# Four graph layers on 50000 nodes: the first two layers computed on edge rows, with pointers scattered into key-value rows and five gather or scatter passes in place of eight up to the end of round one

## The chip, the cores and the metric

The kernel runs on one core of a Trainium2 chip. Its engines are TensorE (PE), VectorE (DVE), ScalarE (ACT), GpSimd (POOL) and SyncE (SP), each with its own instruction queue that it works off in order; semaphores tie the queues together. 16 DMA engines move data between HBM and the core's memory. The metric is the device time of one execution in microseconds (us), and less is better.

## The reference

Four layers of a graph network work on x, 50000 nodes by 96 float32, and 50000 edges (src, dst) sorted by dst. Each layer normalises x per row, takes the positive part and adds its own result to x:

```python
h = jnp.maximum(_layernorm(x), 0.0); x = x + attention(h)   # layer 0
h = jnp.maximum(_layernorm(x), 0.0); x = x + gated(h)       # layer 1
h = jnp.maximum(_layernorm(x), 0.0); x = x + rounds(h)      # layer 2
h = jnp.maximum(_layernorm(x), 0.0); x = x + conv(h)        # layer 3
```

Layer 0, per edge: score = exp(clip(sum over a head of K[src] * Q[dst] * E / sqrt(12))), with 8 heads and E a linear map of 96 edge attributes; it sums V[src] * score and score by dst and divides the one by the other. Layer 1, per edge: the row [h[src], 32 attributes] passes two small networks with gelu, a message and a gate, and the products are summed by dst; then, per node, `update = gelu([h, sums] @ uW1 + ub1) @ uW2 + ub2`, a second layernorm of h + update with weights ln_g and ln_b, and the addition to x. Layer 2: sixteen rounds of h = 0.9 * A h + 0.1 * h0, where A sums by dst with degree factors and has self loops. Layer 3: one more such sum of x @ W, with edge weights.

## The kernel before

The 50000 edges lie as 128 partitions (P) of 392 columns (CH); a batch is J = 8 columns of all partitions, so a pass has NB = 49 batches of 1024 edges or nodes. Tiles of a batch have K = 4 buffers. Since the edges are sorted by dst, sums by dst are a running scan along a partition: `S` is the sum so far from the left, started anew at each new dst by a mask (`scan_s`), and `F` is the sum of what belongs to the first dst of a partition, which the partition before completes.

Access by an index is done by POOL with indirect DMAs, one per column of 128 rows: 8 per batch, 392 in a pass. The table `row_e` tells for each edge where the value of its source lies; the slots of edges follow behind the rows of nodes in tables such as `y_t`.

The program is a chain of stages with a barrier (`retire`) between them. In the order of the kernel before, with the index passes of each in brackets: **n0** normalises x by nodes, makes K, V, Q and stores them [1 pass: a scatter of 16-byte records into `info_t`]; a short stage of degrees; **e0**, the edges of layer 0 [2 gathers, `kv_t` by src and `q_t` by dst]; **n1** divides the sums, adds them to x, normalises [1 gather of the sums `agg0_t`]; **e1**, the messages of layer 1 [1 gather, `rec_t`]; **n2**, the update of layer 1 with two layernorms [1 gather of the sums]; **r0**, the first round of layer 2, beside which all nodes are carried through layer 3 as nodes without incoming edges [2 gathers, `y_t` and `yx_t`]; then fourteen more **rounds**, the **last** one with the preparation of layer 3, and layer 3's edges, which the change does not touch.

Within most stages `skewed(eng, (lag, step), ...)` writes the program of each engine: in tick u the engine runs, in the order of this list, each step for batch u - lag. An engine's queue is in order, so a step that waits holds back all steps that stand behind it in the list. The order of the work around the change is this list alone, one for each engine and stage. The helper `ln_stats` (bn_stats and bn_aggr on DVE) gives mean and variance, `ln_root` the square root on ACT, `ln_scale` reciprocal and offset on DVE, and `ln_norm` eight activations on ACT, one per column. Roots and gelus use different function tables of ACT, so a stage with both loads a table twice per tick.

Of the kernel before, what the change touches and what calls it, by code (L numbers as in the profile page):

```python
# [36 lines left out]
TR = D + 1  # L49
# [113 lines left out]
def program(nc, x, src, dst, edge_attr_32, edge_attr_96, edge_weight,  # L163
# [26 lines left out]
    with outer:  # L190
# [43 lines left out]
        def slots_of(table, first, b):  # L234

            return table[first:first + SLOTS, :].rearrange("(p j) d -> p j d", p=P)[:, bass.ds(b * J, J), :]

# [70 lines left out]
        ptr_n = sb("ptr_n", [P, CH], F32, nodes)  # L308
        ptr_i = sb("ptr_i", [P, CH], I32, nodes)
        kc_n = sb("kc_n", [P, CH, 5], F32, nodes)  # L310
        iroot = sb("iroot", [P, CH], F32, nodes)
# [32 lines left out]
        def gather_slots(act, n, h, index, s_idx, s_free, per):  # L344

            s_free.wait(act, h, per * n)
            A.copy(idx_s[:, h, :], cols(index, 2 * n + h)).then_inc(s_idx[h], 1)
# [25 lines left out]
        with ExitStack() as ph:  # L373
# [11 lines left out]
            aux_i = sb("aux_i", [P, 1], I32, ph)  # L385
            aux_f = sb("aux_f", [P, 1], F32, ph)
# [10 lines left out]
            seg = sb("seg", [P, CH, 4], F32, ph)  # L397
            seg_i = sb("seg_i", [P, CH], I32, ph)
            none = sb("none", [P, CH, 4], F32, ph)
            p_first = ps("p_first", [P, P], ph)  # L400
            p_carry = ps("p_carry", [P, 2], ph)
            s_pad, s_in, s_tail, s_init = sem("padding_set"), sem("edges_loaded"), sem("tails_written"), sem("info_set")
# [3 lines left out]
            s_none = sem("none_ready")  # L406

            with nc.Block() as block:
                @block.sync
                def _(sp):  # L410
# [13 lines left out]
                    for t in (agg0_t, agg1_t):  # L424
                        sp.dma_start(t[ZROW:ZROW + 1, :], zeros[0:1, 0:t.shape[1]]).then_inc(s_tail, 16)
                    sp.wait_ge(s_none, 2)
                    sp.dma_start(info_t.rearrange("(p j) d -> p j d", p=P), none[:]).then_inc(s_init, 16)
                    sp.wait_ge(s_tail, 16 * 11)
                    sp.wait_ge(s_init, 16)
# [3 lines left out]
                def _(pool):  # L433
# [10 lines left out]
                    G.iota(aux_i[:], [[1, 1]], base=AUX, channel_multiplier=1).then_inc(s_iota, 1)  # L444
# [11 lines left out]

                @block.vector
                def _(dve):
# [8 lines left out]
                    own.do(V.memset(none[:], 0.0))  # L467
                    V.memset(none[:, :, 0:1], float(ZROW)).then_inc(s_none, 2)
# [3 lines left out]
                    dve.wait_ge(s_iota, 8)  # L472
# [4 lines left out]
                    own.add(V.tensor_copy(last_f[:], last_i[:]))  # L477
                    own.do(V.tensor_copy(aux_f[:], aux_i[:]))
# [19 lines left out]
                    own.do(V.tensor_scalar(tmp[:], row_f[:], -1.0, aux_f[:], ALU.mult, ALU.add))  # L498
                    own.do(V.tensor_tensor(tmp[:], tmp[:], fm[:], ALU.mult))
                    own.add(V.tensor_tensor(seg[:, :, 0], tmp[:], row_f[:], ALU.add))  # L500
                    own.add(V.tensor_copy(seg[:, :, 1], cnt[:]))
                    own.do(V.tensor_copy(seg[:, :, 2], wsum[:]))
                    own.do(V.tensor_scalar(tmp[:], slot_f[:], -1.0, last_f[:], ALU.mult, ALU.add))
                    own.do(V.tensor_tensor(tmp[:], tmp[:], fm[:], ALU.mult))
                    own.do(V.tensor_tensor(seg[:, :, 3], tmp[:], slot_f[:], ALU.add))
                    own.do(V.tensor_tensor(nxt_f[:], dst_f[:], nxt_f[:], ALU.is_equal))
                    own.do(V.scalar_tensor_tensor(out=tmp[:], in0=nxt_f[:], scalar=float(2 * NONE), in1=dst_f[:],
                                                  op0=ALU.mult, op1=ALU.add))
                    own.add(V.tensor_copy(seg_i[:], tmp[:]))
# [19 lines left out]


            with ExitStack() as p0:
                xs = sb("n0_x", [P, K, J, D], F32, p0)
                hh = sb("n0_h", [P, K, J, D], F32, p0)
                hT = sb("n0_hT", [D + 1, K, 2, 4 * P], F32, p0)
                kvq = sb("n0_kvq", [P, K, J, 3 * D], F32, p0)
                st = sb("n0_st", [P, K, J, 6], F32, p0)
                mv = sb("n0_mv", [P, K, J, 2], F32, p0)
                rn = sb("n0_rn", [P, K, 3, J], F32, p0)
                seg_s = sb("seg_s", [P, K, J, 4], F32, p0)
                tp = [ps(f"n0_tp{g}", [P, 4 * P], p0) for g in range(2)]  # L540
                ob = [ps(f"n0_ob{k}", [P, 3 * D], p0) for k in range(4)]
                s_x, s_st, s_sc = quad("n0_x_in"), quad("n0_stored"), s_stream[0]
                s_mv, s_sd, s_rn, s_h, s_tp, s_tc, s_om, s_ocd, s_oca, s_sl, s_one = map(sem, (
                    "n0_stats", "n0_root", "n0_scale", "n0_h_ready", "n0_tp_full", "n0_tp_copied", "n0_ob_full",
                    "n0_even_copied", "n0_odd_copied", "n0_slots", "n0_ones"))
                s_own1, s_own2 = sem("n0_vector_stats"), sem("n0_vector_scale")

                with nc.Block() as block:
                    @block.sync
                    def _(sp):  # L550
                        def load(b, n, h):
# [1436 lines left out]
```

## Time and profile before

| | us |
|---|---|
| median of 3 runs | 12978.8 (12978.31 to 12985.79) |
| the profiled execution, its time | 12985.27 |
| its span in the trace | 12983.5 |
| POOL busy | 9573.8 (74%) |
| DVE, PE, ACT busy | 6380.8, 6298.3, 3398.5 |
| stages n0 to r0 (31.3 to 4305.8) | 4274.5 |
| from the first instruction of the rounds (4305.8) to the end | 8677.7 |

The mean granted clock of TensorE is 0.712 of full speed. The shares are averages over stages that have different limits, so the trace has to be read stage by stage: the windows below are cut at the first instruction of each stage. Within a stage a pattern repeats 49 times, and the length of one repetition shows which engine sets it.

### The profile page before, as it was taken

Reading aid. Unit: us, or ns where it says so; the run is one execution under the profiler, and the core shown is the slowest. Engines: PE = TensorE matmul, PEld = TensorE weight load, DVE = VectorE, ACT = ScalarE, POOL = GpSimd, SP = SyncE. Lnnn points to the kernel's source line nnn. Section 1 sums busy time; section 2 is a strip of 40 time slices with the busy share of each in tenths; the row PEclk is TensorE's granted clock in tenths of the full one; section 3 lists DMA queues with packets and bytes.
Section 4 is the critical chain, followed back from the end, with each engine's and each line's share of the span. In section 5 each row is a group of like instructions: output and inputs, shape, how many; then the busy total and the mean of one; then the engine's idle time right before and its main releaser. Section 6 shows DMA issues by size and latency. Waiting matters only on the chain. (4 is left out here: it accounts for less than half of the span.)

```text
span 12983.5 us, 128218 instructions
## 1 busy us (share of the span) xinstructions
PE 6298.3 (49%) x17986; PEld 3720.4 (29%) x17986; DVE 6380.8 (49%) x22965; ACT 3398.5 (26%) x12470; POOL 9573.8 (74%) x9820
## 2 busy tenths in 40 slices
PE   6522203876222455555555565555565555575000
PEld 4322102654222233333333233233332333343000
DVE  4344454588666444444444444444444444476444
ACT  5300133478222122222222222222222222265000
POOL 6677777765777777777777777777777777776777
PEclk8655556987555678777787777777777777787555
DMA  5433354378666444444444444444444444465221
GB/s 147 127 99 99 101 149 111 91 200 245 186 186 183 147 145 117 116 113 117 113 118 114 114 117 114 115 117 113 114 117 115 113 117 116 119 216 169 66 66 55
DMA packets 1006628, 1653.50 MB, mean 127 GB/s; under 512 B 471984, under 2 KB 539118, under 8 KB 1006447
## 3 DMA queue, kind: packets, MB, share of 16 engines
q1 hardware_dynamic: 680223, 1153.80, 26.5%
q0 software_dynamic: 326224, 497.99, 18.3%
q14 instruction: 154, 1.26, 0.0%
q8 instruction: 27, 0.44, 0.0%
HBM read 1015.55 MB, written 643.04 MB: 128 GB/s over the span
## 5 line engine op out<-in xcount | busy, mean ns | idle before, releaser
L352 POOL DMA_INDIRECT r_g<-y_t,idx_s x5768 | 5518.8, 957 | 1913.7 <-issue 1793.8
L1520 DVE SCALAR_TENSOR_TENSOR F<-r_g,scan_s,F 128x96 f32<-128x96 f32 x5488 | 1770.1, 323 | 3988.7 <-DMA r_g<-y_t,idx_s 3095.1
L1620 PE MATMUL r_pu<-r_S,ident 128*128 128x384 f32 x2688 | 1717.8, 786 | 2824.4 <-DVE r_S L1522 2824.4
L1648 ACT ACTIVATE H<-r_pu,kc_e 128x96 f32 (+1 forms) x5474 | 1344.3, 356 | 5538.8 <-PE r_pu L1620 5498.3
L1522 DVE SCALAR_TENSOR_TENSOR r_S<-r_S,scan_s,r_g 128x96 f32<-128x96 f32 x5488 | 1720.5, 313 | 0.0
L1620 PEld LDWEIGHTS r_pu<-r_S,ident 128*128 128x128 f32 x2688 | 671.4, 275 | 3569.0 <-DVE r_S L1522 3239.7
L1602 PE MATMUL r_pu<-H,ident 128*128 (+2 forms) x2744 | 1532.3, 650 | 90.4 <-DMA r_c<-c_t 84.4
L1603 PE MATMUL r_pu<-r_c,ident 128*128 128x384 f32 (+1 forms) x2744 | 1352.3, 580 | 0.0
L1602 PEld LDWEIGHTS r_pu<-H,ident 128*128 128x128 f32 x2744 | 775.2, 283 | 764.3 <-issue 654.2
L352 POOL DMA_INDIRECT n_ag<-agg_t,idx_s x784 | 800.5, 1021 | 256.9 <-issue 228.8
L1603 PEld LDWEIGHTS r_pu<-r_c,ident 128*128 128x128 f32 x2744 | 668.8, 244 | 562.6 <-issue 365.0
L1373 PE MATMUL d_po<-w,d_hT 96*128 96x96 f32 x784 | 181.0, 425 | 747.4 <-ACT d_hT L1404 747.4
L1900 POOL DMA_INDIRECT out<-e_o,e_out_s x393 | 446.0, 1135 | 119.7 <-issue 119.7
L1911 PE MATMUL e_pc<-e_S,B 128*128 128x96 f32 x2 | 0.7, 476 | 1054.5 <-DVE e_o L1955 1054.5
L352 POOL DMA_INDIRECT e_g<-z_t,idx_s x392 | 383.9, 979 | 173.2 <-issue 119.2
L762 PE MATMUL e_eo<-w_e,e_eaT 97*128 97x96 f32 x784 | 182.7, 428 | 674.0 <-ACT e_eaT L783 674.0
L1353 POOL DMA_INDIRECT r_yx<-yx_t,r_dst_s x392 | 421.5, 1075 | 119.4 <-issue 119.4
L352 POOL DMA_INDIRECT l_g<-y_t,idx_s x392 | 377.9, 964 | 130.9 <-issue 117.4
L573 POOL DMA_INDIRECT info_t<-seg_s,idx_s x392 | 381.3, 973 | 120.1 <-issue 117.3
L352 POOL DMA_INDIRECT e_kv<-kv_t,idx_s x392 | 375.5, 958 | 119.2 <-issue 119.2
L352 POOL DMA_INDIRECT e_x<-rec_t,idx_s x392 | 373.7, 953 | 119.3 <-issue 119.0
L742 POOL DMA_INDIRECT e_q<-q_t,dst_s x392 | 369.8, 943 | 119.5 <-issue 112.5
(294 smaller groups left out, 9920.4 us busy)
## 6 DMA issues: line engine op xcount, KB each, us to landing
r_c<-c_t SPq DMA_DIRECT2D x686, 384.0 KB
y_t<-H SPq DMA_DIRECT2D x672, 384.0 KB
r_g<-y_t,idx_s POOLq DMA_INDIRECT x5880
yx_t<-n_yx SPq DMA_DIRECT2D x49, 788.0 KB
d_yx<-yx_t SPq DMA_DIRECT2D x49, 788.0 KB, 5.2
kv_t<-n_kvq SPq DMA_DIRECT2D x49, 768.0 KB, 4.0
y_t<-n_yx SPq DMA_DIRECT2D x98, 384.0 KB
n_x<-in_x SPq DMA_DIRECT2D x98, 336.0 KB
```

Source lines behind the costliest of these rows:

```text
L352: G.indirect_dma_start(out=to(j), out_offset=None, in_=table, in_offset=bass.IndirectOffsetOnAxis(ap=idx_s[:, h, j:j + 1], axis=0)).then_i ...
L573: G.indirect_dma_start(out=info_t, out_offset=bass.IndirectOffsetOnAxis(ap=idx_s[:, h, j:j + 1], axis=0), in_=seg_s[:, h, j, :], in_offset ...
L742: G.indirect_dma_start(out=gq[:, h, j, :], out_offset=None, in_=q_t, in_offset=bass.IndirectOffsetOnAxis(ap=dst_s[:, h, j:j + 1], axis=0)) ...
L762: last = T.matmul(eo[g][:, j, :], eaT[:, h, g, j * P:(j + 1) * P], w_e[:], start=True, stop=True)
L1353: G.indirect_dma_start(out=yx[:, h, j, :], out_offset=None, in_=yx_t, in_offset=bass.IndirectOffsetOnAxis(ap=dst_s[:, h, j:j + 1], axis=0) ...
L1520: own.add(V.scalar_tensor_tensor(out=F[:, 0:D], in0=g[:, j, :], scalar=scan_s[:, h, j, 1:2], in1=F[:, 0:D], op0=ALU.mult, op1=ALU.add))
L1522: last = V.scalar_tensor_tensor(out=S[:, h % 2, j, :], in0=before, scalar=scan_s[:, h, j, 0:1], in1=g[:, j, :], op0=ALU.mult, op1=ALU.add)
L1602: T.matmul(to, ident[:], cols(H, b)[:, c, :], start=True, stop=False)
L1603: T.matmul(to, ident[:], cs[:, h % 2, c, :], start=False, stop=False)
L1620: last = T.matmul(pu[h % 2][g][:], ident[:], S[:, h % 2, 4 * g:4 * g + 4, :], start=False, stop=True)
L1648: last = A.activation(v[:, j, :], pu[h % 2][j // 4][:, j % 4, :], ACT.Copy, scale=k[:, j, 0:1])
L1900: G.indirect_dma_start(out=out, out_offset=bass.IndirectOffsetOnAxis(ap=dst_s[:, h, j:j + 1], axis=0), in_=ot[:, h, j, :], in_offset=None, ...
```

## The change

The two first layers are computed on edge rows. Each edge slot holds what belongs to its destination, and one row at the end of a run of equal dst is the node's; nodes without incoming edges are done apart, by nodes, where no sums are needed. The degree stage becomes part of the setup. Stages and index passes afterwards:

- **n0** normalises two sets of 8 rows per batch, the nodes' own rows and the rows of x at the destinations, gathered by `dst_i` [1 gather]; K and V come from the own rows, Q from the destinations'. It also stores x at the destinations (`xd_t`), h and h turned.
- **d1** (new) runs layer 1's update without any sum for all nodes (hidden layer, two layernorms, stores of `x2n_t` and of two copies of `y_t`), and the product of Q and the edge term E. Its index pass scatters an 8-byte pointer into the head of each key-value row [1 scatter]; rows of `kv_t` are now 194 wide, 2 for the pointer.
- **e0** gathers the key-value row with its pointer [1 gather], takes scores, scans (`S` only), divides, adds to x, normalises, turns and stores: what e0, n1 and the first part of n2 did. The pointers make `row_e`.
- **e1** gathers h by `row_e` [1 gather] and runs messages, scan, update and both layernorms in one tick, over twelve lags.
- **r0** gathers `y_t` alone [1 gather]; the edge's own value is read in order from the slots. Start term and value move from DVE to ACT, the additions to PE.

`F` is dropped in e0 and e1; the sum of the first dst is read back by one gather at the end. The diff, cut to the lists of steps and the new pieces that the working speaks of:

```diff
-                        skewed(dve, (0, slots), (1, scale), (3, copy), (0, stats))
-                        skewed(act, (1, norm), (3, copy), (2, turned), (0, lambda b, n, h: ln_root(
+                    skewed(act, (-2, slots), (1, norm), (3, copy), (2, turned), (0, lambda b, n, h: ln_root(
+                    skewed(dve, (1, scale), (3, copy), (0, stats))
...
+                    def step(b, n, h):
+                        after(pool, s_sl, 2 * b + 2)
+                        pool.sem_inc(s_turn_p)
+                        for j in range(J):
+                            G.indirect_dma_start(
+                                out=kv_t.rearrange("r (a w) -> (r a) w", w=WP),
...
+                    skewed(pe, (2, outer_layer), (2, edge_product), (1, hidden), (1, turn))
+                    skewed(act, (-2, slots), (3, norm), (5, norm2), (1, gelu), (1, turned),
+                           (2, lambda b, n, h: ln_root(act, b, mv[:, h], rn[:, h], s_mv, s_sd)),
+                           (4, lambda b, n, h: ln_root(act, b, mv2[:, h], rn2[:, h], s_mv2, s_sd2)))
+                    skewed(dve, (3, scale), (5, scale2), (2, add), (4, update), (2, weigh))
...
-                    skewed(dve, (2, scale), (1, add))
+                    skewed(dve, (3, scale), (1, edges_only(scores)), (2, update), total=NX)
...
-                    skewed(pe, (3, hidden(0)), (4, message(0)), (3, hidden(1)), (4, message(1)), (2, turn))
-                    skewed(act, (-2, slots), (3, gelus(0)), (4, tanh(0)), (3, gelus(1)), (4, tanh(1)), (2, keep),
-                           (2, turned), (2, masks))
+                    skewed(pe, (7, outer_layer(0)), (2, edges_only(turn(0))), (6, hidden_update),
+                           (3, edges_only(hidden(0))), (4, edges_only(message(0))), (7, outer_layer(1)),
+                           (2, edges_only(turn(1))), (5, turn_sums), (3, edges_only(hidden(1))),
+                           (4, edges_only(message(1))), (4, edges_only(carry)), total=NX)
+                    skewed(act, (-2, edges_only(slots)), (2, edges_only(turned(0))), (6, gelu),
+                           (3, edges_only(gelus(0))), (4, edges_only(tanh(0))), (8, norm), (2, edges_only(turned(1))),
+                           (3, edges_only(gelus(1))), (5, sums_turned), (4, edges_only(tanh(1))), (10, norm2),
+                           (3, edges_only(masks)),
...
-                    skewed(pe, (0, product), (-1, turn))
-                    skewed(act, (-2, slots), (1, keep), (-2, norm), (-1, turned),
-                    skewed(dve, (-2, scale), (0, finish), (-3, add), (1, begin), (1, value))
+                    skewed(pe, (0, product), (-1, turn), (1, start), (1, add))
+                    skewed(act, (-2, slots), (0, copy), (1, value), (0, begin), (-2, norm), (-1, turned),
+                    skewed(dve, (-2, scale), (-3, add), (1, sums), (0, finish))
```

In r0, one tick of ACT stood so (`d_h` is layer 3's normalised row, `d_hT` its turned form, `d_rn` the root, `r_yx` the second gather's row):

```order
694 L1390 COPY scan_s<-scan 128x24
695 L1394 COPY kc_e<-r_yx 128x40
696 L341 ACTIVATE d_h<-d_x,d_rn 128x96 x8
697 L1404 COPY d_hT<-d_tp 96x512 x2
698 L328 ACTIVATE d_rn<-d_mv,eps 128x8
```

and stands now so, with `r_y` the round's value, `r_pu` its sum in PSUM, and `r_c` the start term:

```order
1118 L1616 COPY scan_s<-scan 128x24
1119 L1649 COPY d_z<-d_po 128x384 x2
1120 L1630 ACTIVATE r_y<-r_pu,kc_e 128x96 x8
1121 L1623 ACTIVATE r_c<-r_yo,kc_e 128x96 x8
1122 L339 ACTIVATE d_h<-d_x,d_rn 128x96 x8
1123 L1642 COPY d_hT<-d_tp 96x512 x2
1124 L326 ACTIVATE d_rn<-d_mv,eps 128x8
```

Value and start term now stand on ACT, ahead of the normalisation, the turned copies and the root. On DVE, the end of a tick and the begin of the next were these rows:

```order
1242 L1441 TENSOR_TENSOR r_y<-r_S,r_b 128x768
1243 L1443 TENSOR_TENSOR r_y<-r_y,kc_e 128x768
1244 L333 RECIPROCAL d_rn<-d_rn 128x8
1245 L334 SCALAR_TENSOR_TENSOR d_rn<-d_mv,d_rn 128x8
1246 L1464 COPY d_z<-d_po 128x384 x2
1247 L1468 TENSOR_TENSOR d_o<-d_z,d_x 128x768
1248 L1470 TENSOR_TENSOR d_o<-d_o,r_all 128x768
1249 L1448 TENSOR_TENSOR d_x<-d_yx 128x768
1250 L318 BN_STATS d_st<-d_x 128x6 x8
1251 L323 BN_AGGR d_mv<-d_st 128x2 x8
1252 L1428 TENSOR_TENSOR r_c<-r_yx,kc_e 128x768
```

and are now these, with the scan (`r_S`) right behind the statistics:

```order
1369 L361 SCALAR_TENSOR_TENSOR F<-r_g,scan_s,F 128x96
1370 L1684 TENSOR_TENSOR d_x<-d_x,r_all 128x768
1371 L1688 TENSOR_TENSOR d_o<-d_z,d_x 128x768
1372 L331 RECIPROCAL d_rn<-d_rn 128x8
1373 L332 SCALAR_TENSOR_TENSOR d_rn<-d_mv,d_rn 128x8
1374 L1671 TENSOR_TENSOR d_x<-d_x,d_y 128x768
1375 L316 BN_STATS d_st<-d_x 128x6 x8
1376 L321 BN_AGGR d_mv<-d_st 128x2 x8
1377 L359 SCALAR_TENSOR_TENSOR r_S<-r_S,scan_s,r_g 128x96
1378 L361 SCALAR_TENSOR_TENSOR F<-r_g,scan_s,F 128x96
```

The two products of start term and value have left DVE, and the reciprocal with the next batch's statistics now stands ahead of the scan. In e1, the part of an ACT tick from one turned copy on was:

```order
319 L1017 COPY e_xT<-e_tp 128x512
...
325 L1023 ACTIVATE e_mT<-e_pm,c_m 96x512
326 L1025 ACTIVATE e_gT<-e_pg,c_g 96x512
327 L1032 ACTIVATE e_gate<-e_po 128x4
328 L1023 ACTIVATE e_mT<-e_pm,c_m 96x512
329 L1025 ACTIVATE e_gT<-e_pg,c_g 96x512
330 L1032 ACTIVATE e_gate<-e_po 128x4
```

and is now, while the pipeline fills and only the first of the two normalisations has begun:

```order
676 L1329 COPY e_xT<-e_tp 128x512
677 L1359 ACT_TABLE_LOAD
678 L1359 ACTIVATE e_uT<-e_pu,c_u 96x512 x2
679 L1336 ACTIVATE e_mT<-e_pm,c_m 96x512
680 L1338 ACTIVATE e_gT<-e_pg,c_g 96x512
681 L1345 ACTIVATE e_gate<-e_po 128x4
682 L339 ACTIVATE e_ln<-e_h,e_rn 128x96 x8
683 L1329 COPY e_xT<-e_tp 128x512
684 L1336 ACTIVATE e_mT<-e_pm,c_m 96x512
685 L1338 ACTIVATE e_gT<-e_pg,c_g 96x512
686 L1353 COPY e_aT<-e_pu 96x512 x2
689 L326 ACT_TABLE_LOAD
```

The update's gelu, its normalisation, the turned sums and the two table loads now stand between the two halves of the messages.

## Rows read from the trace of the kernel before

**Rows 1.** Windows by stage: start:end, length, busy us (instructions) of PE, PEld, DVE, ACT, POOL, clock, DMA share, GB/s.
```profile
31.30:548.00 516.70, 336.94 (x1176) 230.44 (x1176) 214.72 (x1176) 281.24 (x736) 384.82 (x393) 0.80 0.53 151
...
566.00:1569.00 1003.00, 278.14 (x1178) 242.48 (x1178) 454.70 (x1277) 83.47 (x295) 747.14 (x785) 0.50 0.36 98
1569.00:2117.00 548.00, 0.00 (x0) 0.00 (x0) 298.77 (x1275) 174.39 (x544) 411.56 (x393) 0.50 0.56 144
2117.00:2665.00 548.00, 448.69 (x2378) 312.42 (x2378) 292.10 (x987) 216.34 (x543) 395.23 (x411) 0.87 0.37 88
2665.00:3220.00 555.00, 429.61 (x1936) 275.55 (x1936) 492.39 (x2250) 503.25 (x1166) 376.15 (x377) 0.82 0.85 239
3220.00:4305.80 1085.80, 264.40 (x1178) 240.54 (x1178) 702.69 (x2121) 230.17 (x736) 810.77 (x785) 0.51 0.60 181
```

**Rows 2.** Timeline of POOL in r0: start, us, engine, line, instruction, [idle before <-releaser].
```profile
3650.56 0.94 POOL L352 DMA_INDIRECT r_g<-y_t,idx_s  x1 [0.30 <-issue]
```

**Rows 3.** Timeline of ACT in n0: one normalisation and two turned copies.
```profile
305.07 2.97 ACT L341 ACTIVATE n_h<-n_x,n_rn 128x96 f32<-128x96 f32 x8 [0.61 <-DVE n_rn L334]
...
310.57 1.07 ACT L623 COPY n_hT<-n_tp 96x512 f32<-96x512 f32 x2
```

**Rows 4.** DMA view of the rounds, 5000 to 11000 us: queues' shares, gathers.
```profile
q1 hardware_dynamic: 171648, 459.94, 21.9%
q0 software_dynamic: 149502, 229.94, 19.1%
...
r_g<-y_t,idx_s POOLq DMA_INDIRECT x4672
```

**Rows 5.** Timeline of ACT in n2: one tick, gelu to gelu.
```profile
3145.78 1.26 ACT L1172 ACTIVATE n_uT<-n_pu,c_u 96x512 f32<-96x512 f32 x2
...
3155.23 1.28 ACT L1172 ACT_TABLE_LOAD   x1
3156.53 1.26 ACT L1172 ACTIVATE n_uT<-n_pu,c_u 96x512 f32<-96x512 f32 x2
```

**Rows 6.** Timeline of DVE in e0: from the scores to the scan.
```profile
1011.00 0.98 DVE L799 TENSOR_TENSOR e_q<-e_q,e_kv 128x768 f32<-128x768 f32 x1 [9.70 <-DMA e_q<-q_t,dst_s]
1012.01 1.02 DVE L802 TENSOR_TENSOR e_q<-e_q,e_eo 128x384 f32<-128x384 f32 x2
...
1016.36 0.33 DVE L361 SCALAR_TENSOR_TENSOR e_S<-e_S,scan_s,e_g 128x104 f32<-128x104 f32 x1 [0.19 <-DVE e_g L811]
...
1016.96 0.33 DVE L361 SCALAR_TENSOR_TENSOR e_S<-e_S,scan_s,e_g 128x104 f32<-128x104 f32 x1
```

**Rows 7.** Timeline of DVE in n1: division, addition, statistics, scale.
```profile
1851.56 0.42 DVE L874 TENSOR_SCALAR n_rz<-n_ag 128x64 f32<-128x64 f32 x1 [3.84 <-DMA n_ag<-agg_t,idx_s]
...
1853.81 0.96 DVE L883 TENSOR_TENSOR n_x<-n_x,n_ag 128x768 f32<-128x768 f32 x1
...
1856.98 0.93 DVE L889 TENSOR_TENSOR n_xb<-n_x,r_all 128x768 f32<-128x768 f32 x1
...
1858.06 0.17 DVE L334 SCALAR_TENSOR_TENSOR n_rn<-n_mv,n_rn 128x8 f32<-128x8 f32 x1
```

**Rows 8.** Timeline of DVE in r0: the scan's first operation and what follows it.
```profile
3634.42 0.31 DVE L361 SCALAR_TENSOR_TENSOR r_S<-r_S,scan_s,r_g 128x96 f32<-128x96 f32 x1
...
3639.13 0.96 DVE L1441 TENSOR_TENSOR r_y<-r_S,r_b 128x768 f32<-128x768 f32 x1
...
3641.09 0.20 DVE L333 RECIPROCAL d_rn<-d_rn 128x8 f32<-128x8 f32 x1
```

**Rows 9.** Timeline of DVE in the rounds: the last operation of a scan.
```profile
8007.14 0.31 DVE L1522 SCALAR_TENSOR_TENSOR r_S<-r_S,scan_s,r_g 128x96 f32<-128x96 f32 x1
```

**Rows 10.** Timeline of ACT in the rounds: the value of the same batch.
```profile
8009.70 1.96 ACT L1648 ACTIVATE H<-r_pu,kc_e 128x96 f32 x8 [7.73 <-PE r_pu L1620]
```

**Rows 11.** Timeline of ACT in r0: the root.
```profile
3636.14 0.30 ACT L328 ACTIVATE d_rn<-d_mv,eps 128x8 f32<-128x8 f32 x1
```

**Rows 12.** The page's costliest groups: count, then busy us, mean ns, idle before.
```profile
L1620 PE MATMUL r_pu<-r_S,ident 128*128 128x384 f32 x2688 | 1717.8, 786 | 2824.4 <-DVE r_S L1522 2824.4
```

More of the change, by code:

```diff
@@ L497, in _ @@
                                                    op0=ALU.mult, op1=ALU.add))
[L498 to L502, printed above, removed]
+                    own.add(V.reduce_sum(seen[:, 0:1], fm[:], AX))
@@ new lines, in _ @@
+                    own.add(V.scalar_tensor_tensor(out=dg[:, CH:CH + 1], in0=seen[:, 0:1], scalar=1.0,
+                                                   in1=carry[:, 0:1], op0=ALU.add, op1=ALU.add))
+                    own.do(V.scalar_tensor_tensor(out=wd[:, CH:CH + 1], in0=seen[:, 1:2], scalar=1.0,
+                                                  in1=carry[:, 1:2], op0=ALU.add, op1=ALU.add))
+                    own.add(V.tensor_copy(idx_f[:], at_f[:]))
+                    V.tensor_scalar(root[:], wd[:], 1e-30, None, ALU.max).then_inc(s_r, 1)
@@ L506, in _ @@
+                    dve.wait_ge(s_q, 2)
+                    own.do(V.reciprocal(iroot[:], kc_e[:, :, 2]))
+                    own.add(V.tensor_scalar(kc_e[:, :, 4], iroot[:], 1.0 - ALPHA, None, ALU.mult))
+                    own.do(V.reciprocal(root[:], root[:]))
+                    own.do(V.tensor_tensor(kc_e[:, :, 3], wd[:], root[:], ALU.mult))
                     own.do(V.tensor_tensor(nxt_f[:], dst_f[:], nxt_f[:], ALU.is_equal))
@@ L1152, in outer_layer, with edge_product @@
+                    def edge_product(b, n, h):
+                        for g in range(2):
+                            after(pe, s_tc, 2 * b + 1 + g)
+                            after(pe, s_qe, 2 * b - 1 + g)
+                            for j in range(4):
+                                last = T.matmul(eo[g][:, j, :], eaT[:, h % 2, g, j * P:(j + 1) * P], w_e[:],
+                                                start=True, stop=True)
+                            last.then_inc(s_eo, 1)
                     def outer_layer(b, n, h):
@@ L1164, in slots, with turned @@
                     def slots(b, n, h):
[L1165 to L1166 removed]
+                        s_sc.wait(act, h, 16 * J * n)
+                        A.copy(idx_s[:, h, :], cols(seg_i, b)).then_inc(s_sl, 1)
+                        A.copy(seg_s[:, h], cols(seg, b)).then_inc(s_sl, 1)
+                    def turned(b, n, h):
+                        after(act, s_eo, 2 * b - 2)
+                        for g in range(2):
+                            after(act, s_te, 2 * b + 1 + g)
+                            A.copy(eaT[0:D, h % 2, g, :], te[g][0:D, :]).then_inc(s_tc, 1)
                     def gelu(b, n, h):
@@ L1425, in begin @@
-                    def begin(b, n, h):
-                        after(dve, s_kc, b + 1)
-                        dve.wait_ge(s_cx[h], 32 * n)
-                        V.tensor_tensor(cs[:, h], yx[:, h, :, 0:D], wide(kc_e, b, 1), ALU.mult).then_inc(s_ck, 1)
-                        after(dve, s_ck, b + 1)
-                        ownb.step(b)
-                        ownb.add(V.tensor_tensor(bt[:, h % 2], cs[:, h], yx[:, h, :, 0:D], ALU.add))
-                        ownb.end()
-                    def value(b, n, h):
+                    first.do(V.memset(F[:], 0.0))
```

1504 lines of the change are left out of this document (839 added, 665 removed).

## The prediction

> **What bounds the kernel now.** I read the table of stages first [rows 1]: seven stages run one after the other, each 49 batches of 8 columns, and the diff touches all of them up to 4305.8 us. The 8677.7 us behind that are the same code in both kernels, so I take them as unchanged. In the table the reader is to compare the length of a stage with each engine's busy time: POOL is the fullest engine in the stages of edge rows and of round one (747 of 1003 us, 811 of 1086), ACT and DVE are in the node update (503 and 492 of 555), PE in the messages (449 of 548). Then I looked at one gather [rows 2]: 0.94 us busy and 0.30 us idle ahead of it which nothing in the profile releases, so 8 gathers cost 8 x 1.25 = 10.0 us per batch however idle the other engines are. One pass of 49 batches is then about 490 us plus filling and draining; that is what a stage with one pass lasts now (517 to 555), and two passes are what e0 and r0 last (1003, 1086). Three of eight passes vanish, which at first sight gives back three times some 530 us. But the work of the lost stages is moved into those that remain, so for each stage I ask which engine's list, or which ring of lists, is now longer than 10 us.
>
> **Setup and n0.** The degree stage (548 to 566) goes into the setup: n0 starts at 31.3 + 18 = 49. Per batch n0 now normalises own rows and destination rows: 16 scaled activations on ACT, 2 x 2.97 = 5.9 us [rows 3]; four 96x512 copies out of PSUM at 0.53 [rows 3] make 2.1; four of 128x384, for which I find no row and take somewhat less, 0.47, make 1.9; indices 0.1, root 0.3, and 0.6 from root to norm [rows 3]. That is 10.9, and with hand-overs to PE, two PSUM buffers for four turns, 11.5. POOL needs 10.0, so it hides. DMA: per batch five transfers of 384 KB at 18.0 engine-us, worked out from the rounds (21.9% of 16 x 6000 us over 584 batches of two each [rows 4]), a double one at 36, and 8 gathers at 3.9 (19.1% over 4672 [rows 4]): 157 engine-us over 16 engines, 9.8 us at a full share. ACT decides: 49 x 11.5 + 40 = 603 (bounds 10.6, POOL with drains, and 13, the transfers at a share of 0.75).
>
> **d1, node update without messages, with the edge product.** This is n2's ACT list with one pair of copies more and without its 128x40 copy. n2's tick is 10.75 us from gelu to gelu [rows 5], nearly all of it busy; two copies add 1.07 [rows 3] and a second small copy 0.1: 11.9. POOL now scatters (n0's scatters run at 517/49 = 10.5 per batch), hidden. DMA is the tight one: n2 uses 0.85 x 555 x 16 / 49 = 154 engine-us per batch [rows 1]; d1 drops the gather (31), the 788-KB store (37), and two loads (36), and adds six transfers at 18, one more store of 384-byte pieces (18 to 26) and 8-byte scatters: 178 to 190, which at n2's average share of 0.85 is 13.1 to 14.0, at a full share 11.1 to 11.9. I take 12.8, near ACT's 11.9 since n2 kept its tick of 10.75 with the same kind of transfers: 49 x 12.8 + 56 = 683 (bounds 11.9 and 15). Where a scatter's 8 bytes per packet cost more than n0's now do, it is DMA time, inside these bounds.
>
> **e0, now with n1's work and one scan.** DVE's list: scores, 5.36 from the first product to the first scan [rows 6], less the product with E, 1.05, which moved to d1: 4.3, of which 0.3 is a wait for exp that the later lag hides, so 4.0. The scan keeps S and drops F: 8 operations between 0.33 (back to back) and 0.60 (S and F together), taken as 0.37 because a dependent operation follows at 0.03 (1011.98 to 1012.01) [rows 6]: 3.0. n1's chain from Z to scale: 1851.56 to 1858.23 = 6.7 [rows 7]. Sum 13.5 with the notches; POOL's 10.0 and ACT's 5.5 hide. 49 x 13.5 + 45 = 706 (bounds 13 and 14.5). It replaces e0's 1003 and n1's 548 [rows 1].
>
> **e1, messages and update in one tick.** ACT's list: n2's 10.75 [rows 5] plus the two edge turns (1.07), four gelus (2.5), the two turns of sums (1.06, which n2 had on another engine) and two tanh (0.3): 15.6. The two table loads stay: from load to gelu 1.30 us [rows 5]. The Trainium skill ("ScalarE: Activation LUTs", What ACT_TABLE_LOAD costs) says that each switch costs a load of about 1283 ns and a drain of about 1380 ns; by that rule d1 and e1 would each have a tick 2.76 us longer, some 270 us together, an estimate from that page. The row speaks against it: the load is 1.28 and the gelu starts 0.02 behind it. PE: old messages 448.7 x 0.87 / 49 = 8.0 us at full clock, old update 429.6 x 0.82 / 49 = 7.2 [rows 1], less eight transposes which are now loaded turned: 14.2 to 15.2. So PE at the full clock lies just under ACT, and I worked through both lists: each product that ACT needs is issued two or more steps ahead of it, so the tick is ACT's plus bubbles, 16.4. x 50 + 75 = 895 (bounds 15.6, ACT alone, and 19.5, each engine waiting in turn). It replaces 548 + 555.
>
> **r0, round one without the second pass.** Each engine is light: POOL 10.0, DVE 10.0, ACT 9.7. But the lists close a ring. In a tick DVE runs scale, add, sums, finish; ACT runs copy, value, begin, norm, turned, root. Scale waits for the root at the end of ACT's tick before; sums stands behind scale and add on DVE; value waits for PE's add, which waits for sums; begin, norm, turned and root stand behind value on ACT. So one turn costs: scale 0.35 and add with its statistics 3.2 [rows 7], the scan pairs 3634.42 to 3639.13 = 4.7 [rows 8], sum to value across PE 8007.45 to 8009.70 = 2.25 [rows 9, 10], value 1.9 [rows 10], begin (8 from SBUF with one scale, between value's 1.9 and norm's 2.97) 2.4, norm 2.9 and turned 1.05 [rows 3], root 0.35 with its step to DVE [rows 11]: 19.1. That the order of a list does matter is seen now: DVE's reciprocal starts at 3641.09 although its root was done at 3636.44, behind the scans [rows 8, 11]. At PE's lower clock (0.51 in r0 now) PE itself would be late: ahead of the sum stand its 264.4 / 49 = 5.4 us of now [rows 1] and four start products, 0.79 each on the mean of the rounds [rows 12], which run above this clock, so taken as 1.2: 10.2 in place of DVE's 8.25, and 0.7 more for the sum itself, so the turn is about 21.8. I take 19.6: 24 + 48 x 19.6 + 20 = 985 (bounds 17.5 and 23). Before: 1086.
>
> **The sum** against the profiled execution: 49 + 603 + 683 + 706 + 895 + 985 = 3921 against 4305.8, 385 less. 12985.3 - 385 = 12600; the median of the runs lies 6.5 lower, so 12594. Differences within 0.2% (26 us) count as no change: that is about what a measurement of this kernel can tell.
>
> **Rivals.**
> *(a) r0 runs at its fullest engine.* If the ring is looser than I read it, r0 takes 49 x 10.8 + 40 = 570, 415 less, and the total is 12180. The Trainium skill ("Perfetto Trace Analysis", Identifying the Most-Contended Engine) names the engine with the highest occupancy as the bottleneck; by that, r0 would be POOL's. For it: the rounds run at POOL's pace, though with one value and no norm in the list. Against: the semaphores. Chance 8%.
> *(b) Every pass at POOL's pace:* five times 545 + 49 = 2774, total about 11450. It needs DVE's 13.5 and ACT's 15.6 to be wrong. 3%.
> *(c) DMA binds n0 and d1* at a share of 0.75: 13.1 and 15.5 per batch, (1.6 + 2.7) x 49 = 210 more, total 12805. For it: n0's share is now 0.53 and the transfers grow threefold; against: n2 moved 239 GB/s with a tick that ACT sets [rows 1, 5]. 15%.
> *(d) Slower: PE at its lower level in e1.* The granted clock is 0.50 in e0 and 0.51 in r0 now, where PE is 28% and 24% busy, and 0.87 and 0.82 in the messages and update, at 82% and 77% [rows 1]. Should the new e1 hold PE at 1.2 GHz, its 14.7 us become 29.4: 13.0 x 50 = 650 more, and r0 at its 21.8 gives 110 more: total 13355. It decides, past the gain, from an e1 tick of 16.4 + (385 - 110) / 50 = 21.9 us, a clock of 0.67. Against: PE is 88% busy in that tick, more than in either old stage. 5%.
>
> **How the numbers follow.** Forecast 68%, 12450 to 12740 by the stage bounds (they are independent, so not all at one end); (c) 15, (a) 8, (d) 5, (b) 3, and 1 for a mishap elsewhere. The range of 12400 to 12830 leaves out (a), (b), (d) and the last. Faster: the forecast, (c), (a), (b), less 2 for the tails, 92%; same 2%; slower 6%.
>
> **What would show it.** Stage starts in the new profile: n0 49, d1 about 650, e0 1335, e1 2040, r0 2935, rounds 3920. In r0 POOL should idle some 9 us per batch, waiting for sums, and ACT's value should wait for PE's add while DVE's scale waits for ACT's root; in e1 ACT should be over 90% busy at a granted clock above 0.85; in e0 DVE over 90%; in d1 DMA's share over 0.9. A POOL that is 80% busy in r0 would prove (a), e1 with a clock under 0.67 would prove (d).

## The result, and the profile after

The changed kernel takes 12315.2 us (median of 8 runs, 12311.8 to 12322.6) against 12982.0 for the kernel before (8 runs): a ratio of 0.9486, 95% interval 0.9476 to 0.9497, or 667 us less. It is faster, as forecast, but by 1.7 times as much as the 385 us of the sum, and below the range of 12400 to 12830.

The profiled execution took 12305.12 us, with a span of 12303.4. Its windows, cut at the first instruction of each stage, answer to [rows 1]; in order setup, n0, d1, e0, e1, r0 and the untouched rest, with busy us of PE, PEld, DVE, ACT, POOL, then clock, DMA share and GB/s:

```profile
0.00:42.10 42.10, 1.39 (x4) 1.00 (x4) 32.39 (x70) 2.60 (x4) 2.70 (x13) 1.00 0.16 38
42.10:614.40 572.30, 402.19 (x2352) 384.20 (x2352) 262.98 (x1765) 477.59 (x1275) 377.02 (x393) 0.83 0.79 270
614.40:1242.00 627.60, 475.18 (x2156) 364.71 (x2156) 458.23 (x2107) 553.91 (x1272) 420.40 (x394) 0.68 1.02 277
1242.00:1919.30 677.30, 97.35 (x402) 72.93 (x402) 599.94 (x2089) 362.47 (x843) 406.31 (x393) 0.50 0.71 233
1919.30:2727.00 807.70, 720.97 (x3954) 493.43 (x3954) 586.82 (x2692) 729.21 (x1688) 378.27 (x396) 0.94 0.65 177
2727.00:3641.50 914.50, 503.77 (x1766) 373.36 (x1766) 469.77 (x1821) 452.25 (x1520) 402.87 (x392) 0.69 0.53 170
3641.50:12303.40 8661.90, 4539.96 (x10136) 2422.96 (x10136) 3889.44 (x13810) 1906.98 (x8448) 6440.07 (x6665) 0.75 0.41 118
```

Where the time went, stage by stage (e1 and r0 overlap by 19 us at their seam; ticks are the means between equal instructions of first and last batch, e1's is that of its middle):

| | predicted us | measured us | predicted tick | measured tick |
|---|---|---|---|---|
| setup | 49 | 42 | | |
| n0 | 603 | 572 | 11.5 | 10.9 |
| d1 | 683 | 628 | 12.8 | 11.95 |
| e0 | 706 | 677 | 13.5 | 12.95 |
| e1 | 895 | 808 | 16.4 | 14.6 |
| r0 | 985 | 914 | 19.6 | 17.8 |
| rounds to the end | 8678 | 8662 | | |

None of the five stages is an exception: each came out shorter, by 4 to 10%. In none of them does POOL set the pace; it is busy for 377 to 420 us of each.

r0's ring is there. One turn in the changed kernel, from one value on ACT to the next (ACT timeline):

```profile
3209.91 1.96 ACT L1630 ACTIVATE r_y<-r_pu,kc_e 128x96 f32<-128x96 f32 x8 [6.54 <-PE r_pu L1589]
3211.71 2.25 ACT L1623 ACTIVATE r_c<-r_yo,kc_e 128x96 f32<-128x96 f32 x8
3213.83 2.98 ACT L339 ACTIVATE d_h<-d_x,d_rn 128x96 f32<-128x96 f32 x8
3216.69 1.07 ACT L1642 COPY d_hT<-d_tp 96x512 f32<-96x512 f32 x2
3217.64 0.33 ACT L326 ACTIVATE d_rn<-d_mv,eps 128x8 f32<-128x8 f32 x1
...
3228.30 1.96 ACT L1630 ACTIVATE r_y<-r_pu,kc_e 128x96 f32<-128x96 f32 x8 [6.72 <-PE r_pu L1589]
```

DVE in the same stretch (timeline), from the scan's first operation (on S) and its last (on F) to the next turn's:

```profile
3203.49 0.29 DVE L359 SCALAR_TENSOR_TENSOR r_S<-r_S,scan_s,r_g 128x96 f32<-128x96 f32 x1
...
3207.79 0.31 DVE L361 SCALAR_TENSOR_TENSOR F<-r_g,scan_s,F 128x96 f32<-128x96 f32 x1
...
3218.07 0.20 DVE L331 RECIPROCAL d_rn<-d_rn 128x8 f32<-128x8 f32 x1 [7.73 <-ACT d_rn L326]
...
3221.49 0.29 DVE L359 SCALAR_TENSOR_TENSOR r_S<-r_S,scan_s,r_g 128x96 f32<-128x96 f32 x1
```

POOL there (timeline), the last gather of a batch and the first of the next; [rows 2] had 0.30 between any two:

```profile
3210.37 0.94 POOL L350 DMA_INDIRECT r_g<-y_t,idx_s  x1 [0.30 <-issue]
3218.94 1.24 POOL L350 DMA_INDIRECT r_g<-y_t,idx_s  x1 [7.62 <-ACT idx_s L345]
```

PE there (timeline), its sum:

```profile
3208.16 1.56 PE L1589 MATMUL r_pu<-r_S,ident 128*128 128x384 f32 x4 [0.68 <-DVE F L361]
```

Each engine idles 6.5 to 7.7 us at one place of a turn (PE 7.62 ahead of the product that needs ACT's turned copy), and the waits name each other: ACT's value waits for PE's sum, PE's sum for DVE's scan, DVE's reciprocal for ACT's root, POOL's next gather for ACT's indices. The members are root 0.43, scale and add 3.4, scan 4.6 (to the end of its last operation, 3208.10), PE 1.8, value 1.8, begin 2.1, norm 2.9, turned 0.95: 18.0, as from scan to scan (3203.49 to 3221.49). PE's 1.8 answers to the 2.25 of [rows 9, 10]. The semaphore that PE waits for is raised by F, although the sum needs S alone, whose last operation ended 0.2 us earlier.

In e1, one tick of ACT (timeline), which is 99.6% busy there; it answers to [rows 5]:

```profile
2301.24 0.49 ACT L326 ACTIVATE e_rn<-e_mv,eps 128x8 f32<-128x8 f32 x2
2301.64 0.18 ACT L345 COPY idx_s<-row_e 128x8 int32 x1
2301.72 0.57 ACT L1329 COPY e_xT<-e_tp 128x512 f32<-128x512 f32 x1
2302.32 1.28 ACT L1359 ACT_TABLE_LOAD   x1
2303.61 1.26 ACT L1359 ACTIVATE e_uT<-e_pu,c_u 96x512 f32<-96x512 f32 x2
2304.77 0.68 ACT L1336 ACTIVATE e_mT<-e_pm,c_m 96x512 f32<-96x512 f32 x1
...
2315.86 0.49 ACT L326 ACTIVATE e_rn<-e_mv,eps 128x8 f32<-128x8 f32 x2
```

14.62 us from root to root, without one wait. Two columns matter: the start times advance by 0.57 to 0.60 per gelu and copy, while the column of durations says 0.68 and up to 1.26 for two, since each of these activations begins about 0.1 us before the one ahead of it ends (a table load does not).

### The profile page after: what moved, and what is told of

Read it like the earlier page. It is cut to its first block and busy times, and to the rows that moved or that the text cites. A ratio compares the mean times of both kernels' runs of the same rounds, so it can differ in the third digit from the quotient of the medians.

```text
span 12303.4 us, 139876 instructions
## 1 busy us (share of the span) xinstructions
PE 6740.8 (55%) x20770; PEld 4112.6 (33%) x20770; DVE 6299.6 (51%) x24353; ACT 4485.0 (36%) x15047; POOL 8427.6 (68%) x8645
## 5 line engine op out<-in xcount | busy, mean ns | idle before, releaser
L350 POOL DMA_INDIRECT e_kv<-kv_t,idx_s x392 | 405.2, 1034 | 282.7 <-issue 135.6
L350 POOL DMA_INDIRECT e_x<-h_t,idx_s x392 | 372.1, 949 | 282.0 <-PE e_tp L1256 169.5
L792 POOL DMA_INDIRECT kv_t<-seg_s,idx_s x392 | 416.9, 1063 | 129.4 <-issue 115.4
L350 POOL DMA_INDIRECT n_x<-in_x,idx_s x392 | 370.2, 944 | 149.6 <-issue 130.0
L1014 PE MATMUL e_tp<-ident,e_h 128*96 128x128 f32 x400 | 96.8, 423 | 603.3 <-ACT e_hT L1055 522.6
L2159 DVE TENSOR_TENSOR e_g<-e_g,scan_s 128x768 f32<-128x768 f32 x49 | 47.7, 974 | 559.6 <-DMA e_g<-z_t,idx_s 559.6
```

Source lines behind the costliest of these rows:

```text
L350: G.indirect_dma_start(out=to(j), out_offset=None, in_=table, in_offset=bass.IndirectOffsetOnAxis(ap=idx_s[:, h, j:j + 1], axis=0)).then_i ...
L792: G.indirect_dma_start(out=kv_t.rearrange("r (a w) -> (r a) w", w=WP), out_offset=bass.IndirectOffsetOnAxis(ap=idx_s[:, h, j:j + 1], axis= ...
L1014: last = T.transpose(tp[g][0:D, j * P:(j + 1) * P], hh[:, h, 4 * g + j, :], ident[:])
L2159: own.do(V.tensor_tensor(g_[:, h], g_[:, h], scan_s[:, h, :, 2:3].to_broadcast([P, J, D]), ALU.mult))
```

## The experiments

Kernels of one group ran on one chip, beside the kernel before; chips differ by up to 0.5% (before: 13048, 12994, 12999), nearly all of it in the rounds, so verdicts go by the ratio and by the stage in each profile. In the diffs, lines that are left out are marked by "...". "r0" below is from the first root of layer 3 to the first index copy of the rounds: 895 us in the changed kernel (2746.1 to 3641.5); e1 is from its first index copy to that root, 827.

**1. The ring in r0: value and begin behind the root.**

```diff
-                    skewed(act, (-2, slots), (0, copy), (1, value), (0, begin), (-2, norm), (-1, turned),
-                           (-3, lambda b, n, h: ln_root(act, b, mv[:, h], rn[:, h], s_mv, s_sd)))
+                    skewed(act, (-2, slots), (0, copy), (-2, norm), (-1, turned),
+                           (-3, lambda b, n, h: ln_root(act, b, mv[:, h], rn[:, h], s_mv, s_sd)), (1, value), (0, begin))
```

> Changed kernel with one list of r0 reordered: on ACT, value and begin go behind norm, turned and root. Nothing is added or taken away. Theory (ring): r0's tick of 17.9 us is a ring root, scale, add, sums, PE's add, value, begin, norm, turned, root in which each engine waits for the next; with value and begin last, the root no longer stands behind the sums of the same tick, the ring then spans two ticks, and the tick falls to the fullest engine, 10.0 to 11.5 us: r0 from 914 to about 590 us (560 to 640), the whole to about 11990. Rival 1 (TensorE's lower level): PE's own work, 6.9 us at full clock, is 13.8 at 1.2 GHz; if it is what the tick waits for, r0 falls to no less than 715, the whole to about 12115. Rival 2 (the gathers or DMA set r0): no change, within 20 us of 12315.

Measured: ratio 0.9197 (0.9184 to 0.9209). r0 took 526.7 us (2744.9 to 3271.6), 369 less; in ACT's timeline the wait for value is 1.2 to 1.4 in place of 6.5, and the tick 10.4 here, 10.2 on the mean:

```profile
3006.06 1.96 ACT L1630 ACTIVATE r_y<-r_pu,kc_e 128x96 f32<-128x96 f32 x8 [1.18 <-PE r_pu L1589]
...
3016.46 1.96 ACT L1630 ACTIVATE r_y<-r_pu,kc_e 128x96 f32<-128x96 f32 x8 [1.39 <-PE r_pu L1589]
```

POOL's gather (timeline) now follows at its own pace over the seam of two batches:

```profile
3010.29 0.94 POOL L350 DMA_INDIRECT r_g<-y_t,idx_s  x1 [0.30 <-ACT idx_s L345]
3011.54 1.02 POOL L350 DMA_INDIRECT r_g<-y_t,idx_s  x1 [0.30 <-issue]
```

Nothing but the order of seven steps changed, so the ring was the cause and neither rival holds. By the stage's whole window it is 914 less 369, some 546 us, below the expected 560 to 640 too: POOL sets the tick now, for between 2850 and 3200 us it is busy for 267 of 350 us and the rest is the 0.30 us ahead of each of 274 gathers. The granted clock is 0.87 in this stage and DMA's share 0.88, both higher than in the changed kernel.

**2. Half of it: begin alone behind the root.**

```diff
-                    skewed(act, (-2, slots), (0, copy), (1, value), (0, begin), (-2, norm), (-1, turned),
-                           (-3, lambda b, n, h: ln_root(act, b, mv[:, h], rn[:, h], s_mv, s_sd)))
+                    skewed(act, (-2, slots), (0, copy), (1, value), (-2, norm), (-1, turned),
+                           (-3, lambda b, n, h: ln_root(act, b, mv[:, h], rn[:, h], s_mv, s_sd)), (0, begin))
```

> Changed kernel, in r0 only begin (eight activations that make the start term, 2.12 us from start to start) is moved behind the root on ACT; value stays ahead of norm. Theory (ring): one member of the ring is taken out, so the tick shortens by just that member, 17.9 - 2.1 = 15.8 us, r0 by about 100 us (914 to 812), the whole to 12213. Rival (an engine or a transfer sets the tick): ACT's work is the same and it is half idle, so nothing changes, within 15 us of 12315.

Measured: ratio 0.9399 (0.9385 to 0.9413); r0 793.4 us (2746.5 to 3539.9), 102 less, just the member that left the ring (2.1 x 49). ACT's work was the same. For this member the ring's arithmetic holds to about a microsecond.

**3. e1 without table loads.**

```diff
-                           (7, lambda b, n, h: ln_root(act, b, mv[:, h], rn[:, h], s_mv, s_sd)),
+                           (7, lambda b, n, h: near_root(b, mv[:, h], rn[:, h], s_mv, s_sd)),
...
+                        A.activation(rn[:, 2, :], mv[:, :, 1], ACT.Identity, bias=eps[:]).then_inc(s_sd, 1)
```

> Changed kernel, in e1 both roots use ScalarE's identity in place of the square root, so that the two function tables are no longer loaded in turn (the values of layer 1's normalisation are then wrong; all else is as before). ACT's tick of 14.62 us falls by 2 x 1.3 to 12.0. Theory (ACT sets e1, PE stands close behind at 14.2 us per tick at full clock): PE becomes the bound, e1 shortens by only 0.3 to 0.5 us per tick, 15 to 25 us in 50 ticks. Rival 1 (ACT alone, PE's busy time is overstated): e1 shortens by 2.3 to 2.6 per tick, 115 to 130 us. Rival 2 (a drain of about 1.38 us goes with each load): 5.2 us less ACT per tick, but the same floor by PE.

This kernel leaves the square root out, both times. Measured: ratio 0.9452 (0.9437 to 0.9466); e1 789 us (1919.7 to 2709.2), 37 less, where ACT alone would have given 115 or more. PE is now busy without a gap (windows, middle of e1):

```profile
2050.00:2600.00 550.00, 550.00 (x3164) 384.04 (x3163) 463.02 (x2143) 488.39 (x1258) 280.72 (x293) 1.00 0.72 205
```

So ACT sets e1 and PE stands some 0.7 us per tick behind it, a little more room than expected. The drain that the Trainium skill ("ScalarE: Activation LUTs", What ACT_TABLE_LOAD costs) adds to each load does not show here either: in the timeline above the copy ends at 2302.29, the load starts at 2302.32 and the gelu at 2303.61.

**4. d1's stores in long pieces.** **5. One store more in d1.**

```diff
-            yx = sb("d1_yx", [P, K, J, 2 * D], F32, p0)
+            yx = sb("d1_yx", [P, K, 2, J, D], F32, p0)
...
```

```diff
-                        for t in y_t:
+                        for t in (*y_t, c_t):
                             sp.dma_start(rows_of(t, 0, b), yx[:, h, :, 0:D]).then_inc(s_st[h], 16)
```

> Changed kernel, in d1 the updated x and the new y lie in two tiles' halves of 3072 bytes per partition in place of alternating pieces of 384 bytes; the three stores move the same bytes in longer pieces. Theory (DMA sets d1, whose 16 queues show a share of 1.06): per batch about 207 engine-us fall by 3 x 8 to some 183, 10.8 us, under ACT's 11.7 per tick; d1 falls from 12.2 to 11.7 per tick, 628 to about 600 us, the whole by 25 to 30. Rival (ACT and DVE set d1): no change, within 5 us.

> Changed kernel with one store more in d1: the new y is written a third time, in pieces of 384 bytes, to a table that is overwritten later. That adds some 26 engine-us per batch. Theory (DMA sets d1 at a share above 1): 26 / 16 / 1.05 = 1.55 us per tick, d1 628 to about 702 us, the whole about 75 slower than the changed kernel. Rival (ACT sets d1 and the share above 1 is how it is counted): under 15 us.

Measured: with long pieces ratio 0.9458 (0.9445 to 0.9471) and d1 606.2 us, 21 less; with one store more 0.9553 (0.9537 to 0.9568) and d1 713.8, 86 more. The hardware queue in the middle of d1 (DMA view, 700 to 1150 us: packets, MB, share of 16 engines) in the changed kernel:

```profile
q1 hardware_dynamic: 146035, 129.06, 104.6%
```

and in the same view with long pieces:

```profile
q1 hardware_dynamic: 50483, 137.88, 92.5%
```

The packets took 58 engine-us per MB in the changed kernel and 48 with long pieces (share x 16 x 450 us over MB). So DMA did bind d1, but not from its start. In the changed kernel the first 22 or so ticks last 11.58, ACT's pace (ACT is busy for 195 of the 200 us from 700 on); then they last 12.2, and DVE waits for loaded rows (waits of DVE, 920 to 1180 us: us in total, times, longest):

```profile
DVE d_h L888 <- DMA d_h<-h_t: 43.6, 22, 2.7
```

In 700 to 900 us this wait came 3 times. The share is counted up to 1.06 and not to the 0.85 that I took for a ceiling. With long pieces nearly all ticks last 11.58 and ACT is the bound (busy 440 of 450 us), which is why the stage gained but 0.4 us per tick.

**6. The second scan back in e0 and e1.**

```diff
+                            own1.do(V.scalar_tensor_tensor(out=F[:], in0=g_[:, h, j, :], scalar=scan_s[:, h, j, 1:2],
+                                                           in1=F[:], op0=ALU.mult, op1=ALU.add))
```

> Changed kernel with one part undone: the second scan F (eight operations of DVE per batch, its result unused) runs beside S again in e0 and in e1, so a pair takes 0.58 to 0.60 us in place of S alone at 0.36. Theory (DVE sets e0, ACT sets e1): e0's tick rises from 12.95 by 8 x 0.23 = 1.8 us, e0 by about 90 us (677 to 767); e1, where DVE is busy 11.7 of 14.62 us, does not change (under 10 us). The whole is about 95 slower than the changed kernel. Rival (gathers or DMA set e0 too): under 20 us in e0. Second rival (DVE closes a ring with ACT and PE in e1): e1 rises by up to 1.8 x 50 = 90 as well.

Measured: ratio 0.9576 (0.9561 to 0.9591); e0 779.4 us (1245.1 to 2024.5), 102 more: DVE sets e0, and dropping F is worth 102 us there. e1 took 853 in place of 827, not the 90 more of the second rival and not nothing either. Its ticks at the full granted clock last 14.6 as before; the time was lost in ticks whose mean clock is 0.8 to 0.9, see experiment 8.

**7. The addition of ln_b moved from e0 to e1.**

```diff
-                        dve.wait_ge(s_sb[h], 16 * n)
-                        V.tensor_tensor(xb[:, h], x1[:, h], r_all[:, 1:2, :].to_broadcast([P, J, D]), ALU.add
-                                        ).then_inc(s_xb, 1)
...
+                        own4.do(V.tensor_tensor(v, v, r_all[:, 1:2, :].to_broadcast([P, J, D]), ALU.add))
```

e0's store then takes x itself, and x waits for the store four batches back in place of the sum.

> Changed kernel with one addition moved: x + ln_b (one 128x768 operation of DVE per batch, 0.85 us from start to start) is done in e1's update in place of e0's. Same result. Theory as for the second scan: e0 falls by 0.85 x 50 = 42 us (677 to 635), e1 takes the operation at no cost since DVE idles 2.9 us of its tick there. The whole 40 less than the changed kernel. Rival (a ring in e1 through DVE's update): e1 rises by as much as e0 falls, 0.

Measured: ratio 0.9472 (0.9459 to 0.9486); e0 663.2, 14 less, not 42. The timeline of DVE names what took the addition's place:

```profile
1507.13 0.20 DVE L331 RECIPROCAL e_rn<-e_rn 128x8 f32<-128x8 f32 x1 [0.44 <-ACT e_rn L326]
```

In the changed kernel the addition ran from 1510.29 and the reciprocal followed it at 1511.13 without a wait: it had covered DVE's wait for ACT's root. Of the 0.84 per tick that the addition had taken, about 0.5 went back there, and some 0.1 to longer distances at the scan and ahead of the addition to x. e1, which took the operation over, rose by 7, so the two stages together gained 7 us; the ratio's interval still reaches the changed kernel's 0.9486. The forecast had taken an operation's cost without asking what it hid.

**8. Q's copies in n0 on DVE.**

```diff
-                            A.copy(qs[:, h, 4 * g:4 * g + 4, :], qb[g][:]).then_inc(s_qc, 1)
...
-                    skewed(dve, (1, scale), (3, copy), (0, stats))
...
+                            V.tensor_copy(qs[:, h, 4 * g:4 * g + 4, :], qb[g][:]).then_inc(s_qc, 1)
...
+                    skewed(dve, (1, scale), (3, copy), (0, stats), (3, copy_q))
```

> Changed kernel with the two copies of Q in n0 moved from ACT (0.74 each batch pair, 1.5 with their starts) to the end of DVE's list. ACT's tick in n0 falls from 10.34 to about 8.9. Theory (ACT sets n0, POOL stands close behind at 10.0): n0 falls from a mean of 11.0 per tick to 10.3 at best, 572 to 540 us, the whole by 15 to 35. Rival (DMA, share 0.85 of 290 GB/s, or POOL's gathers set n0's mean of 11.0): no change, within 8 us. Second rival (DVE's stats come too late for the root): n0 is slower.

Measured: ratio 0.9471 (0.9457 to 0.9484). n0 took 542.1 us, 30 less, within the 15 to 35. That is 0.6 per tick; the two copies had taken 0.74 in ACT's timeline from start to start, not 1.5. But e1, whose code is the same, took 850 in place of 827. Windows in its middle show where: among ticks of 14.62, at a clock of 1.00, some last 16 to 18 us, and in these the mean granted clock is 0.8 to 0.9 (in the first of them the dip comes one tick earlier).

```profile
2100.00:2120.00 20.00, 19.20 (x114) 13.51 (x113) 16.69 (x87) 19.94 (x49) 11.81 (x13) 1.00 0.68 184
2120.00:2140.00 20.00, 20.00 (x87) 11.74 (x87) 14.97 (x64) 18.85 (x46) 9.02 (x10) 0.83 0.71 202
```

That is rival (d) of the prediction in small. That the clock is the cause is argued from this coincidence, as no run sets it. What decides that it appears in some kernels and not in others stays open: here the work ahead of e1 differs, its own does not.

**9. The changed kernel again, and two that join the edits.** The first joins 1, 4 and 8; the second adds 7, with one more edit that puts the wait for the root behind the scores:

```diff
-                    skewed(dve, (3, scale), (1, edges_only(scores)), (2, update), total=NX)
+                    skewed(dve, (1, edges_only(scores)), (3, scale), (2, update), total=NX)
```

> The changed kernel itself, unaltered, beside the two that follow, so that they are compared on the same chip. Expected from what was measured: a ratio to the kernel before of 0.949, and stages d1, e0, e1 of 628, 677 and some 827 us to the first root of r0. If the pieces of the time that differ between runs of one kernel lie in the rounds, which no edit here touches, the stages up to r0 agree within 3 us with those of the first profile.

> Changed kernel with three edits, each of another stage: r0's ACT list with value and begin last (-369 in its stage alone), d1's contiguous stores (-21), n0's Q copies on DVE (-30). Theory (each stage has its own bound and a barrier at its end, so savings of stages add up): 420 less than the changed kernel on the same chip. Rival (what n0 saves is lost again in e1 through TensorE's clock, as the granted clock of 0.95 to 0.98 in e1 in the run with the copies alone may mean): 20 less saved.

> As the kernel with three edits, and with the addition of ln_b moved from e0 to e1 and, in e0's DVE list, scale behind scores. Alone the moved addition saved 14 us in e0, not 42, as the reciprocal then waited 0.44 us for ACT's root, which the addition had covered. Theory (the wait for the root ends next): with scores between root and scale the wait is hidden, the tick falls by the full 0.85, e0 677 to about 636, 27 less than with the moved addition alone; e1 rises by 7, so the whole is 35 less than with three edits. Rival (something else, the gathered rows or the loads, sets e0 at 12.7): e0 stays at 660.

Measured: the changed kernel again 12326.8 us, ratio 0.9485 (0.9470 to 0.9499); d1 624, e0 677, e1 826, r0 896; the rounds to the end 8678.1 where the first profile had 8661.9, in a kernel that is the same and beside the 8677.7 of the kernel before. So the 16 us that the rounds seemed to give in the first profile are not shown to be an effect of the change. Three edits: 11920.4, ratio 0.9174 (0.9161 to 0.9186), 406 less than the changed kernel beside it; e1 took 847, so the 20 of the rival were lost there. Five edits: 11884.2, ratio 0.9143 (0.9131 to 0.9156), 443 less; e0 640.1, 37 less, so the wait for the root was what stood next, and e1 853. The last kernel beats both kernels of the change.

## Why the prediction was wrong, point by point

**The stages' bounds were named rightly, except in d1.** ACT sets n0 and e1, DVE e0, the ring r0: experiments 1, 2, 3, 6 and 8 each moved the named bound and the time followed. The signs asked for are there: value waits for PE's add, scale for the root; ACT is 99.6% busy in e1's middle at a clock of 1.00, DVE 92% in e0's. In d1 I put ACT and DMA close together; ACT set the first half and DMA the second (4 and 5), at a higher share than I allowed.

**The terms were mis-sized, all one way.** The step that failed is the length of the ticks: of the 280 us that the stages missed by, e1 made 87, r0 71, d1 55, n0 31, e0 29 and the setup 7.

In e1 it is "the tick is ACT's plus bubbles, 16.4", and the measured tick is 14.62. ACT's 15.6 took over n2's 10.75 of [rows 5] whole, though that tick holds a wait and a copy of its own stage (ACT timeline of the kernel before):

```profile
3149.26 2.97 ACT L341 ACTIVATE n_ln<-n_h,n_rn 128x96 f32<-128x96 f32 x8 [0.41 <-DVE n_rn L334]
3152.13 0.21 ACT L1182 COPY n_yx<-kc_n 128x40 f32<-128x40 f32 x1
```

The same gelus, roots, normalisations and loads take 9.9 in e1's list. The steps that were added to them, put at 4.9, took 4.75: gelus, sums and tanh 0.5 less than their durations, which count twice the 0.1 us by which each overlaps the next, less 0.3 for two small copies that the sum had left out. The bubbles of 0.8 are zero, since PE does run ahead of ACT.

In r0 the ring's 19.1 was 18.0: PE's step, taken from the rounds, was 0.45 too long, begin, which was a guess between two rows, 0.3, and scan, value, turned, and scale with add 0.1 each. "I take 19.6" added half a microsecond for a PE at the lower clock. The clock was 0.69 in the stage, yet PE's work ahead of the sum ran beside DVE's 8.0 us: PE's sum began 0.06 us behind the scan's last operation.

In d1, 12.8 stood between two sizes that were both too small and worked against each other: 178 to 190 engine-us of DMA per batch, where 58.4 per MB and 3.53 MB a batch (137.88 MB over the 39 batches of 450 us with long pieces) make some 206, at a share of 0.85, where 1.06 was counted. ACT's 11.9 was 11.58, and the mean tick 11.95. That the miss was no larger is partly luck.

In n0 the mean tick is 10.9 and equals the list's sum without the 0.6 for hand-overs, but by chance: the list itself was shorter (10.34 in the shortest ticks; the copies of 128x384 took 0.37 each, not 0.47), and waits for PE and DVE added the rest.

In e0 each of the three parts was right to 0.3 us, as DVE's timeline shows, which has scores 3.8, scan 2.9 and the chain from Z to scale 6.5; the parts of the prediction add up to 13.7, not 13.5, and the mean tick is 12.95:

```profile
1498.42 0.96 DVE L1071 TENSOR_TENSOR e_qe<-e_qe,e_kv 128x768 f32<-128x768 f32 x1
...
1502.21 2.86 DVE L1097 SCALAR_TENSOR_TENSOR e_S<-e_S,scan_s,e_g 128x104 f32<-128x104 f32 x8 [0.31 <-DVE e_g L1088]
1505.11 0.20 DVE L1103 TENSOR_SCALAR e_rz<-e_S 128x64 f32<-128x64 f32 x1
...
1511.58 0.96 DVE L1071 TENSOR_TENSOR e_qe<-e_qe,e_kv 128x768 f32<-128x768 f32 x1
```

**The range failed by a sentence of its own:** the stage bounds "are independent, so not all at one end". They were not independent: the ticks were put together on the long side in each stage, with durations in place of distances, ticks and steps of other stages taken over whole, and in e1 and r0 an allowance on top that was not needed; each such microsecond is paid some 49 times in each stage. Had the ends been added, the low end would have been 49 + 559 + 639 + 682 + 855 + 884 = 3668 for the stages, or 12341 for the median, still above the result by 26: e1's tick also lay below its stated floor of 15.6, and e0's just below its 13.

**The rivals.** (a), r0 at its fullest engine, did not happen, but experiment 1 made it true by one list: some 546 us by the stage's window where I had written 570. The rule that the engine with the highest occupancy is the most contended, TensorE being judged by other measures (the Trainium skill, "Perfetto Trace Analysis", Identifying the Most-Contended Engine), would have named DVE in r0, busy 470 of 914 us; experiment 2, which left DVE's work alone and took 102 us off, speaks against it here. (b) did not happen. (c) is half true: DMA does bind the second half of d1, but the time fell, as the share rose above the ceiling I set. (d) did not happen in the changed kernel (clock 1.00 in e1's middle) and shows in part with experiment 8.

## What to carry to other kernels

Sum an in-order engine's list by the distance from start to start in a row that shows such a sequence, not by the durations of its parts, and take the waits and copies of the old stage out of a tick that is borrowed from it; where the engine is the bound and the others run ahead, add no allowance. When one way of estimating makes all the terms of a sum, their errors can add, and the range has to reach as far as all of them together. When every engine of a stage idles for a third of each batch, write down who waits for whom across the seam of two ticks: if it closes into a ring, the order of one list can be worth much: moving two steps to the end of ACT's took 369 us off here, where the whole change had given 667.

## What the runs showed that was not expected

The busy share of the DMA engines can be counted above 1 (1.06 over 450 us, at 288 GB/s); with pieces of 3072 in place of 384 bytes in d1's stores it was 0.94 at 307 GB/s. TensorE's granted clock can dip within single ticks (0.83 over 20 us) in a stage that otherwise holds 1.00, and where it did so again and again, in four of the kernels measured, the stage took 20 to 27 us more than 827, though its code was the same in two of them. What brings it on stays open. The rounds, which no kernel here changed, took 8662 to 8722 us on the chips used: more than some of the edits are worth, so a difference of that size has to be read from its own stage.
